# Attention steps in another order, statistics by tile, two transposes a step earlier

## The chip, the cores and the metric

The kernel runs on one core of a Trainium2 chip. The metric is the device time of one execution in microseconds. Engines: TensorE (PE, with its weight loads PEld), VectorE (DVE), ScalarE (ACT), GpSimd (POOL), SyncE (SP).

## What is computed

Two layers follow each other on x (8 x 256 tokens of 512) with the context ctx (the same shape):

```
x = x + attention(LN(x), ctx)          # 16 heads of 128, a bias key and a bias value
x = x + attention(LN(x), ctx)          # second set of weights
x = x + gelu(LN(x) @ w_fc1 + b) @ w_fc2 + b
# second layer: x are the latents, keys from [ctx, x], 16 heads of 32, mask on ctx
a = softmax(mask(q k / 32)) v @ out_w + out_b + x
out = gelu(rms(a) @ mlp_w1 + b) @ mlp_w2 + b + x
```

All operands are float32 and every product is made of three passes: each operand is split into a high part (rounded to the matmul type) and a low part (the rest), and hi*hi, hi*lo and lo*hi are added up.

## The kernel before

**Staging.** The batch is worked in two halves of 1024 tokens, each half as two pairs (p = 0, 1) of 512 tokens. Weights come in sets of four groups of 1024 columns (Q, K, V, O; in the MLPs the same space holds w1 and w2). SP loads a group into `w_raw` as soon as it is free, ScalarE makes its high part (`split_hi`, L648), POOL subtracts for the low part (`w_lo_part`, L446; for V also `vrow`, L445).

**Order by hand.** Five instruction streams, one for each engine, walk the same list of segments (`SEGS`, made by `schedule`). TensorE's products go into a ring of four PSUM banks, one job each; a job's letter says what it is: Q, K, V projections; T transposes of normalised probabilities; C context; O output projection; L transposes of layer-normalised rows; Y transposes of ctx; F and G the two MLP layers; X transposes of x. The order of the jobs in a segment (`STEP`, `late_step`, `LAST`, `PRO`, `MLP_...`) gives each its bank, and `ring_free` and `ring_full` count in that order, so each engine must drain the banks in it. A job waits until the job four places earlier is drained.

**A step.** An inner step (`STEP`, L56) works one weight set for one pair; the loop body is a p=1 and a p=0 step. ScalarE writes the high part of each result (`hi_of`, L658 and L660), VectorE the low part (`lo_of`, L884 and L886). V goes through a staging buffer of two slots (`stage_v`, L897; ScalarE L665; POOL's subtraction L463, `tmp_done`), and so do the LN rows (`stage_ln`, L908). Scores go to two PSUM buffers: VectorE takes the row maximum (L917) and scales it (L919), ScalarE makes the exponential (L670), VectorE the reciprocal of the sum (L923), POOL multiplies (`norm`, L479). Score j waits for the exponentials of j-2. A step's T jobs use the probabilities of the step before. The order is Q0 Q1 K0 K1 T0 T1 V0 C0 T2 T3 V1 C1, scores 0 and 1, O0 O1, score 2, O2, score 3, O3. Only p=0 steps split weights: ScalarE splits WQ after Q, WK and WO after K, ahead of the T split, and WV behind the scores.

**Where LN sits.** A late step (`late_step`, three in each half) brings the LN of the next phase in: statistics of a pair's four tiles (L926, L932), `rstd_of` in POOL (L457, L459), `normalise` (L956; L954 in the second MLP), four L transposes behind C1, and Q behind the first two outputs. `pro` starts each half, `last` ends the second attention, `mlp_in` has the LN of pair 1 inside the first MLP set, `mlp_ctx` (first half only) transposes the next half's ctx, `l1` is the second layer's attention and ends with the LN of the second MLP. `add_row` (L964) adds the bias row to the residual.

## Time and profile before

| | us |
|---|---|
| median of three runs | 3686.86 (3685.98 to 3691.48) |
| the profiled execution | 3688.14, its span 3686.3 |
| busy TensorE / VectorE / ScalarE / POOL | 3449.7 / 1947.9 / 1706.0 / 1356.1 |
| mean granted TensorE clock | 0.979 of full speed (2.4 GHz; the lower level is 1.2) |

In a timeline row the first number is the start in us from the span's start, the second the length, and in brackets stands how long the engine had been idle and who ended that. All products stand under L1251 (scores are told by their tile), all transposes under L1271. The stretches chosen below begin and end with the first matmul of a segment: 6.31 is the start of `pro`, 67.68 and 584.98 late steps with p=0, 543.06 one with p=1, 692.53 an inner p=1 step and 722.69 the p=0 step behind it, 1030.59 the last inner step with `last`, 1805.69 `mlp_ctx` with the second `pro`. Rows that are not shown repeat these: there are 28 inner p=1 and 28 inner p=0 steps, two late steps of each of the three kinds and two `last`.

### The profile page before, as it was taken

How to read it: one execution, taken by the hardware profiler on the slowest of the kernel's cores; microseconds unless marked ns; L12 is line 12 of the kernel's file. 1: busy time of each engine (PE TensorE's matmuls, PEld its weight loads, DVE VectorE, ACT ScalarE, POOL GpSimd, SP SyncE). 2: the span in 40 equal slices, each digit the busy share in tenths (PEclk: the TensorE clock that was granted, in tenths of full speed). 3: DMA queues.
4: the chain of work that ended last, by engine and by line, in shares of the span. 5: the costliest groups of instructions: out<-in, count | busy, mean ns of one | idle time of the engine just before them, and what ended most of it. 6: DMA issues, size and time to landing. Idle time of an engine off the chain costs nothing. (4 is left out here: it accounts for less than half of the span.)

```text
span 3686.3 us, 56168 instructions
## 1 busy us (share of the span) xinstructions
PE 3449.7 (94%) x19904; PEld 2960.0 (80%) x19904; DVE 1947.9 (53%) x3568; ACT 1706.0 (46%) x3681; POOL 1356.1 (37%) x1454
## 2 busy tenths in 40 slices
PE   6999998999989999989979999989999899999899
PEld 5788887888878878877868888878888688788777
DVE  4444455444453378884244444554444534888742
ACT  3444443444433377773324444434444333777632
POOL 3334344343433244343233333343333322543421
PEclk8999999999999999999989999999999999999999
DMA  2101010010101211112111111101111112111111
GB/s 100 50 26 51 26 51 29 26 51 26 51 26 56 78 27 38 24 34 81 60 63 49 31 46 31 46 29 43 35 40 37 32 55 73 31 38 24 41 58 37
DMA packets 65814, 161.46 MB, mean 44 GB/s; under 512 B 21456, under 2 KB 21456, under 8 KB 64656
## 3 DMA queue, kind: packets, MB, share of 16 engines
q1 hardware_dynamic: 59136, 135.77, 12.0%
q0 software_dynamic: 6544, 23.91, 2.5%
q8 instruction: 83, 1.36, 0.2%
q14 instruction: 51, 0.42, 0.0%
HBM read 138.68 MB, written 8.39 MB: 40 GB/s over the span
## 5 line engine op out<-in xcount | busy, mean ns | idle before, releaser
L1251 PE MATMUL ring<-w_hi,arena 128*128 128x512 f32 x2176 | 730.2, 399 | 28.3 <-DVE arena L886 17.7
L446 POOL TENSOR_TENSOR w_lo<-w_raw,w_hi 128x1024 fp32r<-128x1024 f32 (+1 forms) x224 | 501.6, 2248 | 647.9 <-ACT w_hi L648 647.9
L479 POOL TENSOR_SCALAR probs<-probs,rc 128x256 f32<-128x256 f32 (+1 forms) x768 | 417.8, 560 | 469.0 <-DVE rc L923 468.5
L670 ACT ACTIVATE probs<-scores,nms 128x257 f32<-128x257 f32 (+1 forms) x768 | 411.1, 543 | 313.6 <-DVE nms L919 310.4
L1251 PE MATMUL ring<-hT_hi,w_hi 128*128 128x512 f32 (+1 forms) x1280 | 483.2, 378 | 47.6 <-POOL hT_lo L463 47.2
L1251 PEld LDWEIGHTS ring<-w_hi,arena 128*128 128x128 f32 x2176 | 409.1, 188 | 132.7 <-DVE arena L886 29.9
L1251 PE MATMUL ring<-hT_lo,w_hi 128*128 128x512 f32 (+1 forms) x1280 | 479.8, 375 | 0.0
L1251 PE MATMUL ring<-hT_hi,w_lo 128*128 128x512 f32 (+1 forms) x1280 | 479.6, 375 | 0.0
L886 DVE SCALAR_TENSOR_TENSOR arena<-ring,pa,arena 128x512 fp32r<-128x512 f32 x256 | 191.4, 749 | 491.4 <-ACT arena L660 491.4
L913 DVE TENSOR_TENSOR res<-ring,res 128x512 f32<-128x512 f32 x416 | 286.0, 690 | 304.5 <-PE ring L1251 300.7
L1251 PE MATMUL ring<-w_lo,arena 128*128 128x512 f32 x1088 | 427.9, 393 | 0.0
L660 ACT ACTIVATE arena<-ring,pa 128x512 fp32r<-128x512 f32 x256 | 176.3, 689 | 501.7 <-PE ring L1251 501.7
L1271 PE MATMUL ring<-ident,probs 128*128 128x128 f32 x2352 | 326.2, 285 | 63.0 <-DVE probs L956 22.4
L884 DVE TENSOR_TENSOR arena<-ring,arena 128x512 fp32r<-128x512 f32 x512 | 328.8, 682 | 63.0 <-ACT arena L658 62.7
L463 POOL TENSOR_TENSOR arena<-tmp,arena 128x512 fp32r<-128x512 f32 x160 | 206.2, 1289 | 412.5 <-ACT arena L665 412.5
L1251 PE MATMUL ring<-w_hi,cT_hi 128*128 128x256 f32 x1152 | 338.4, 294 | 17.9 <-DVE arena L1173 8.5
L917 DVE TENSOR_REDUCE nm<-scores 128x2 f32<-128x514 f32 (+1 forms) x384 | 333.7, 869 | 38.6 <-PE scores L1489 21.8
L1271 PEld LDWEIGHTS ring<-ident,probs 128*128 128x128 f32 x2352 | 271.9, 145 | 97.5 <-POOL probs L479 25.1
L1251 PE MATMUL ring<-w_lo,cT_hi 128*128 128x256 f32 x1152 | 326.7, 284 | 0.0
L1251 PE MATMUL ring<-w_hi,cT_lo 128*128 128x256 f32 x1152 | 326.4, 283 | 0.0
L1251 PEld LDWEIGHTS ring<-hT_hi,w_hi 128*128 128x128 f32 x1280 | 247.1, 193 | 94.7 <-POOL hT_lo L463 31.5
L648 ACT ACTIVATE w_hi<-w_raw 128x1024 fp32r<-128x1024 f32 x208 | 216.4, 1049 | 214.9 <-PE ring L1251 214.3
(97 smaller groups left out, 6273.8 us busy)
## 6 DMA issues: line engine op xcount, KB each, us to landing
w_raw<-wsets SPq DMA_DIRECT2D x208, 512.0 KB, 3.6
vr_raw<-vrows SPq DMA_DIRECT2D x52, 256.0 KB, 3.8
arena<-arena POOLq DMA_DIRECT2D x32, 256.0 KB, 3.1
res<-x SPq DMA_DIRECT2D x16, 256.0 KB, 3.8
latents<-res POOLq DMA_DIRECT2D x4, 1024.0 KB, 4.8
arena<-arena POOLq DMA_DIRECT2D x32, 128.0 KB, 2.2
res<-latents POOLq DMA_DIRECT2D x4, 1024.0 KB, 6.0
out<-res SPq DMA_DIRECT2D x16, 256.0 KB, 2.0
```

The lines of the kernel that those rows point to most:

```text
L446: ins = g.tensor_tensor(W[1][:, lo:lo + width], w_raw[:, lo:lo + width], f32(W[0][:, lo:lo + width]), ALU.subtract)
L463: g.tensor_tensor(dst_lo, src, f32(dst_hi), ALU.subtract).then_inc(tmp_done, 1)
L479: ins = g.tensor_scalar(dst[:, q, :], dst[:, q, :], rc[:, j, q:q + 1], 1.0, ALU.mult, ALU.mult)
L648: a_.activation(W[0][:, c], w_raw[:, c], ACT.Copy).then_inc(w_hi[grp], 1)
L660: ins = a_.activation(dst, src, ACT.Identity, bias=bias)
L670: ins = a_.activation(dst[:, q, :], S[sp][:, q, 0:width], ACT.Exp, bias=nms[:, j, q:q + 1], scale=scale, accum_out=rsum[:, j, q:q + 1])
L884: ins = v_.tensor_tensor(dst_lo, src, f32(dst_hi), ALU.subtract)
L886: ins = v_.scalar_tensor_tensor(out=dst_lo, in0=src, scalar=bias, in1=f32(dst_hi), op0=ALU.add, op1=ALU.subtract)
L913: v_.tensor_tensor(res[:, tile, :], ring[s.bank(e)][:, :], res[:, tile, :], ALU.add).then_inc(ring_free, 1)
L917: v_.tensor_reduce(nm[:, j, :], S[sp][:, :, 0:width], AX.X, ALU.max).then_inc(nm_done, 1)
L1251: ins = t_.matmul(dst, lhs[a], rhs[b], start=(k == 0), stop=(k == n - 1))
L1271: ins = t_.transpose(bank[:, c * P:(c + 1) * P], src, ident[:, :])
```

## The change

- Inner step: the order becomes Q0 Q1 K0 T0 T1 K1 C0 T2 T3 V0 C1 V1, then score 0, O0, score 1, O1, score 2, O2, score 3, O3. In p=0 ScalarE splits WO after Q0, WQ between V0 and C1, WK after V1, WV after the second exponential; POOL's subtractions go V0, WQ, V1, WK, WV.
- Late step: same front; the L transposes follow C1, then V1, O0, O1, Q0, Q1, scores 0 and 1, O2, score 2, O3, score 3. Statistics: three tiles first, the fourth behind the T split. `add_row` is taken apart and goes between the outputs and Q's split.
- Second attention: the last pair of inner steps leaves the loop; its p=0 step (`STEP_AHEAD`) takes the first two transposes of `last` behind score 3, and three of the four tile statistics. POOL normalises probabilities 0 and 1 there ahead of WV. `last` has its four outputs behind the L transposes.
- `pro`: in the first half statistics and normalise stand around K, the L transposes come ahead of V0, and V1 between scores 1 and 2. In the second half x's statistics and the normalise move into `mlp_ctx`, and L comes first. `mlp_ctx` alternates F and Y jobs.
- Second layer: the first two F jobs of the second MLP move from the end of `l1`, ahead of its last two output jobs, to `mlp_in`.

The streams of the five engines are changed alike; the diff, cut to its core:

```diff
-STEP = Q[:2] + K[:2] + T[:2] + [V[0], C[0]] + T[2:] + [V[1], C[1]] + O
+AHEAD = each("T", 1, 2)
+BODY = K[:1] + T[:2] + [K[1], C[0]] + T[2:] + [V[0], C[1]]
+STEP = Q[:2] + BODY + [V[1]] + O
+STEP_AHEAD = Q[:2] + BODY + [V[1]] + O[:3] + AHEAD + O[3:]
 
 
 def late_step(p):
-    return (K[:2] + T[:2] + [V[0], C[0]] + T[2:] + [V[1], C[1]] + each("L", p) + O[:2] + Q[:2] + O[2:])
-
-
-LAST = T[:2] + [C[0]] + T[2:] + [C[1]] + O[:2] + each("L", 0) + O[2:]
-PRO = each("Y", 0) + K[:2] + [V[0]] + each("Y", 1) + [V[1]] + each("L", 0) + Q[:2]
-PRO_NEXT = K[:2] + V[:2] + each("L", 0) + Q[:2]
+    return BODY + each("L", p) + [V[1]] + O[:2] + Q[:2] + O[2:]
...
+LAST = [C[0]] + T[2:] + [C[1]] + each("L", 0) + O
+PRO = each("Y", 0) + K[:2] + each("L", 0) + [V[0]] + each("Y", 1) + Q[:2] + [V[1]]
+PRO_NEXT = each("L", 0) + K[:2] + [V[0]] + Q[:2] + [V[1]]
...
-MLP_CTX = F0 + each("Y", 0) + F1 + G0 + each("Y", 1) + G1J
+Y0, Y1 = each("Y", 0), each("Y", 1)
+MLP_CTX = ([e for pair in zip(F0, Y0) for e in pair] + [F1[0]] + G0 +
+           [F1[1], Y1[0], F1[2], Y1[1], F1[3], Y1[2], Y1[3]] + G1J)
...
-    return plan + [("c", u, G1 - 1)] + each("L", 0) + [("x", u, 1)] + F0[:2] + [("o", u, 0), ("o", u, 1)]
+    return plan + [("c", u, G1 - 1)] + each("L", 0) + [("x", u, 1), ("o", u, 0), ("o", u, 1)]
...
+                put(1, Seg("step", STEP, h, n + HP - 2, phase=a, p=1, scores=B_STEP))
+                put(1, Seg("step", STEP_AHEAD, h, n + HP - 1, phase=a, p=0, scores=B_STEP))
+                ahead = segs[-1][1][0]
+                put(1, Seg("last", LAST, h, n + HP - 1, phase=2, p=1, src=ahead))
...
                 if s.h == 0:
                     split_lo(WK, s.n)
+                    rstd_of(0, ln_of(s, 0), EPS_LN)
                     split_lo(WV, s.n)
-                rstd_of(0, ln_of(s, 0), EPS_LN)
+                ln_lo(s, 0)
...
-                if p == 0:
-                    if not s.late:
-                        split_lo(WQ, n + 1)
-                    split_lo(WK, n + 1)
-                v_lo(s, i, 1 - p, 1)
                 if s.late:
                     ln_lo(s, 1 - p)
-                    if p == 0:
+                elif p == 0:
+                    split_lo(WQ, n + 1)
+                v_lo(s, i, 1 - p, 1)
+                if p == 0:
+                    split_lo(WK, n + 1)
+                    if s.ahead():
+                        norms(s, i, 0, range(2))
+                    split_lo(WV, n + 1)
+                    if s.late:
                         split_lo(WQ, n + 1)
-                if p == 0:
-                    split_lo(WV, n + 1)
-                if s.late and p == 0:
-                    next_phase(s.h, s.phase)
...
+                if s.kind == "mlp_ctx":
+                    rstd_of(0, (s.h + 1) * LN_HALF, EPS_LN)
...
-                    q_hi(s, i)
+                    q_hi(s, i, (0,))
                     if p == 0:
-                        split_hi(WQ, n + 1)
-                k_hi(s, i)
-                if p == 0:
-                    split_hi(WK, n + 1)
-                    act.wait_ge(ring_free, s.begin(i) + 4)
-                    split_hi(WO, n)
...
+                        split_wo(s, i)
+                    q_hi(s, i, (1,))
+                k_hi(s, i, 0)
...
                 for t in range(2):
                     hi_of(s, i, T[t], apt[0][:, t, :])
...
-                v_hi(s, i, 1 - p, 0)
+                if s.late and p == 0:
+                    split_hi(WO, n, False)
+                k_hi(s, i, 1)
                 hi_of(s, i, C[0], ac[0][:, 0, :], pc[:, 0:1])
...
-                v_hi(s, i, 1 - p, 1)
+                v_hi(s, i, 1 - p, 0)
+                if p == 0:
+                    split_hi(WK if s.late else WQ, n + 1)
                 hi_of(s, i, C[1], ac[0][:, 1, :], pc[:, 1:2])
...
+                v_hi(s, i, 1 - p, 1)
+                if p == 0:
+                    act.wait_ge(ring_free, s.job(K[1], i) + 5)
+                    copy_pa(n + 1)
+                    split_hi(WK, n + 1)
+                exps_of(s, i, 0)
+                exps_of(s, i, 1)
+                if p == 0:
                     act.wait_ge(ring_free, s.job(V[1], i) + 5)
                     split_hi(WV, n + 1)
+                exps_of(s, i, 2)
+                if s.ahead():
+                    for t in range(2):
+                        hi_of(s, i, AHEAD[t], apt[0][:, t, :])
+                exps_of(s, i, 3)
...
                 if s.h == 0:
                     transposed(s, "Y", 0, cT)
+                    x_stats(0)
+                else:
+                    dve.wait_ge(ph_ld, 32 * (s.h * PHASES + s.phase + 1))
+                    stage_ln(s, 0)
...
+                    for t in range(3):
+                        tile_stats(q, t)
...
+                t_lo(s, i, 0)
+                t_lo(s, i, 1)
+                if s.late:
+                    tile_stats(q, 3).then_inc(st_done, 1)
+                    aggregate(q, ln)
...
+                    stage_v(s, i, V[1], n + p)
                     dve.wait_ge(ring_free, s.job(O[0]) + 4)
                     add_out(s, i, O[0], p * TP)
+                    add_row(q, ln, (0,))
                     add_out(s, i, O[1], p * TP + 1)
...
+                    add_row(q, ln, (1,))
+                    q_lo(s, i, (0,))
+                    ins = add_row(q, ln, (2, 3))
+                    if q == 1:
+                        ins.then_inc(ph_used, 1)
+                    q_lo(s, i, (1,))
+                    nmax(b[0], 0, 0, SEQ + 1, SCALE0)
+                    nmax(b[1], 1, 1, SEQ + 1, SCALE0)
                     add_out(s, i, O[2], p * TP + 2)
...
+                stage_v(s, i, V[1], n + p)
+                dve.wait_ge(ring_free, s.job(V[1], i) + 5)
+                nmax(b[0], 0, 0, SEQ + 1, SCALE0)
+                add_out(s, i, O[0], p * TP)
+                stats_behind(s, 0)
+                nmax(b[1], 1, 1, SEQ + 1, SCALE0)
+                recip(b[0], 0)
+                add_out(s, i, O[1], p * TP + 1)
+                stats_behind(s, 1)
+                recip(b[1], 1)
+                nmax(b[2], 2, 0, SEQ + 1, SCALE0)
+                add_out(s, i, O[2], p * TP + 2)
+                recip(b[2], 2)
+                nmax(b[3], 3, 1, SEQ + 1, SCALE0)
+                if s.ahead():
+                    for t in range(2):
+                        lo_of(s, i, AHEAD[t], apt[0][:, t, :], apt[1][:, t, :])
+                    stats_behind(s, 2)
+                add_out(s, i, O[3], p * TP + 3)
+                recip(b[3], 3)
+
+            def stats_behind(s, t):
+                if s.ahead():
+                    dve.wait_ge(ring_free, s.job(O[t]) + 5)
+                    tile_stats(0, t)
...
+                        if s.kind == "mlp_ctx" and e == ("G", 1, 0):
+                            x_stats(s.h + 1)
+                        if s.kind == "mlp_ctx" and e == ("G", 1, 2):
+                            normalise(0, (s.h + 1) * LN_HALF, False)
...
+                scores(s.score(0), 0)
+                scores(s.score(1), 1)
+                v_job(s, None, 0, 1)
                 pe.wait_ge(ring_free, s.job(Q[1]) + 5)
-                for j in range(B_STEP):
-                    scores(s.score(j), j)
+                scores(s.score(2), 2)
+                scores(s.score(3), 3)
...
-                k_jobs(s, i, q)
+                if s.late and s.phase == 0 and s.h == 0:
+                    pe.wait_ge(ring_free, s.begin() + 3)
+                k_job(s, i, q, 0)
                 p_transposes(s, i, 0)
                 p_transposes(s, i, 1)
-                if p == 1:
-                    pe.wait_ge(w_lo[WV], n + 2)
-                proj_v(s, i, V[0], [(cT, q * TP), (cT, q * TP + 1)])
+                k_job(s, i, q, 1)
                 pe.wait_ge(ring_free, s.job(T[1], i) + 5)
                 pe.wait_ge(tmp_done, s.stage0(i) + 2)
                 context(s, i, 0, p)
...
+                if p == 1:
+                    pe.wait_ge(w_lo[WV], n + 2)
+                v_job(s, i, q, 0)
                 pe.wait_ge(ring_free, s.job(T[3], i) + 5)
                 context(s, i, 1, p)
...
                 if s.late:
                     ln_transposes(s, q, ln_of(s, q))
+                    v_job(s, i, q, 1)
...
+                v_job(s, i, q, 1)
+                pe.wait_ge(ring_free, s.job(K[1], i) + 5)
+                scores(b[0], 0)
+                if p == 0:
+                    pe.wait_ge(w_lo[WO], n + 1)
+                pe.wait_ge(ring_free, s.job(C[1], i) + 5)
+                output(s, i, 0)
+                scores(b[1], 1)
+                output(s, i, 1)
+                scores(b[2], 2)
                 output(s, i, 2)
-                if s.late:
-                    scores(b[2], 2)
-                else:
-                    scores(b[3], 3)
+                scores(b[3], 3)
+                if s.ahead():
+                    p_transposes_ahead(s, 0)
+                    p_transposes_ahead(s, 1)
                 output(s, i, 3)
```

## Rows read from the trace of the kernel before

**Rows 1.** Waits of TensorE: who waited for whom, us in total, times, longest.
```profile
PE ring L1251 <- POOL hT_lo L463: 47.2, 12, 6.1
PE ring L1251 <- DVE arena L884: 33.9, 32, 1.9
...
PE ring L1271 <- DVE probs L956: 22.4, 7, 11.1
...
PE ring L1271 <- POOL probs L479: 16.5, 12, 5.6
...
PE ring L1271 <- DVE probs L954: 9.7, 4, 4.5
```

**Rows 2.** Busy time by stretch: start:end length, engines (instructions), clock, DMA share, GB/s.
```profile
6.31:67.68 61.37, 36.17 (x168) 31.22 (x169) 24.15 (x42) 16.10 (x33) 18.66 (x16) 0.79 0.34 118
67.68:111.95 44.27, 35.74 (x202) 30.08 (x201) 26.10 (x48) 18.17 (x42) 22.79 (x17) 0.94 0.11 33
692.53:722.69 30.16, 29.90 (x186) 26.73 (x184) 14.85 (x30) 12.14 (x30) 12.09 (x18) 1.00 0.09 26
722.69:754.12 31.43, 30.18 (x186) 26.80 (x185) 14.61 (x28) 14.37 (x34) 10.58 (x8) 1.00 0.17 50
543.06:584.98 41.92, 35.76 (x202) 30.08 (x201) 22.55 (x44) 14.49 (x33) 17.48 (x22) 0.92 0.06 20
584.98:630.93 45.95, 36.47 (x203) 30.82 (x201) 27.28 (x48) 16.95 (x36) 22.72 (x17) 0.93 0.13 37
1030.59:1091.58 60.99, 46.27 (x266) 39.92 (x264) 31.08 (x57) 23.64 (x49) 23.57 (x24) 0.90 0.13 39
1805.69:1900.52 94.83, 75.33 (x361) 62.42 (x360) 34.45 (x59) 30.19 (x53) 24.12 (x19) 0.90 0.27 89
```

**Rows 3.** Timeline of TensorE around an inner p=0 step: start, us, work, [idle before <-releaser].
```profile
656.93 0.88 PE L1251 MATMUL scores<-arena 128*128 128x258 f32 x6
...
659.02 0.88 PE L1251 MATMUL scores<-arena 128*128 128x258 f32 x6
...
661.12 0.39 PE L1251 MATMUL ring<-hT_hi,w_hi 128*128 128x512 f32 x1
...
672.01 1.03 PE L1271 MATMUL ring<-ident,probs 128*128 128x128 f32 x8
672.80 0.36 PE L1251 MATMUL ring<-w_hi,cT_hi 128*128 128x256 f32 x1
...
676.91 1.66 PE L1251 MATMUL ring<-arena 128*128 128x256 f32 x12 [0.99 <-DVE arena L884]
...
679.21 0.36 PE L1251 MATMUL ring<-w_hi,cT_hi 128*128 128x256 f32 x1
...
682.16 1.59 PE L1251 MATMUL ring<-arena 128*128 128x256 f32 x12
683.58 1.61 PE L1251 MATMUL scores<-arena 128*128 128x258 f32 x12
685.45 0.50 PE L1251 MATMUL ring<-w_hi,arena 128*128 128x512 f32 x1 [0.26 <-DVE arena L886]
```

**Rows 4.** Timeline of ScalarE in that step: the split of two transposes.
```profile
674.79 1.07 ACT L658 ACTIVATE arena<-ring 128x512 fp32r<-128x512 f32 x2
```

**Rows 5.** Timeline of VectorE, late p=0 step of the second attention: one score scaling.
```profile
626.60 2.41 DVE L919 TENSOR_SCALAR nms<-nm 128x2 f32<-128x2 f32 x1
```

**Rows 6.** Timeline of POOL at the same time: one weight subtraction.
```profile
626.60 2.38 POOL L446 TENSOR_TENSOR w_lo<-w_raw,w_hi 128x1024 fp32r<-128x1024 f32 x1
```

**Rows 7.** Part 5 of the page: group xcount | busy, mean ns | idle before, releaser.
```profile
L670 ACT ACTIVATE probs<-scores,nms 128x257 f32<-128x257 f32 (+1 forms) x768 | 411.1, 543 | 313.6 <-DVE nms L919 310.4
...
L463 POOL TENSOR_TENSOR arena<-tmp,arena 128x512 fp32r<-128x512 f32 x160 | 206.2, 1289 | 412.5 <-ACT arena L665 412.5
...
L648 ACT ACTIVATE w_hi<-w_raw 128x1024 fp32r<-128x1024 f32 x208 | 216.4, 1049 | 214.9 <-PE ring L1251 214.3
```

**Rows 8.** Timeline of VectorE in the first late step: the normalise of four tiles.
```profile
83.93 2.73 DVE L956 TENSOR_SCALAR probs<-res,mv,rstd 128x512 f32<-128x512 f32 x4
```

More of the change, by code:

```diff
@@ L144, in set, with ahead @@
         return self.n if i is None else i + self.n
+    def ahead(self):
+        return AHEAD[0] in self.order
     def outputs_after(self, name):
@@ L187, in schedule @@
             put(1, Seg("step", late_step(1), h, n, phase=a, p=0, late=True, scores=B_STEP))
-            put(HP - 1, Seg("step", STEP, h, n, phase=a, p=1, scores=B_STEP),
+            put(HP - 1 - a, Seg("step", STEP, h, n, phase=a, p=1, scores=B_STEP),
                 Seg("step", STEP, h, n + 1, phase=a, p=0, scores=B_STEP))
@@ L200, in schedule @@
         n = n0 + SET_MLP2
-        put(1, Seg("mlp_in", MLP_IN2, h, n, phase=4))
+        put(1, Seg("mlp_in", MLP_IN, h, n, phase=4))
         put(FG - 2, Seg("mlp", MLP_MID, h, n + 1, phase=4))
@@ L706, in pro @@
                     split_hi(WV, s.n)
-                k_hi(s, None)
+                if s.h:
+                    ln_hi(s, 0)
+                for hd in range(2):
+                    k_hi(s, None, hd)
+                if s.h == 0:
+                    ln_hi(s, 0)
                 v_hi(s, None, 0, 0)
@@ L1002, in pro @@
                 k_lo(s, None, 1)
+                if s.h == 0:
+                    normalise(0, ln, False)
+                    dve.wait_ge(ph_ld, 32 * (s.h * PHASES + s.phase + 1))
+                    stage_ln(s, 0)
                 stage_v(s, None, V[0], s.n)
@@ L1043, in step @@
                     normalise(q, ln, False)
-                stage_v(s, i, V[1], n + p)
+                stage_v(s, i, V[0], n + p)
                 c_lo(s, i, 1)
+                b = [s.score(j, i) for j in range(B_STEP)]
                 if s.late:
@@ L1130, in mlp_in @@
                         gelu_lo(s, None, e)
-                        if e == ("F", 0, 2 if second else 1):
+                        if e == ("F", 0, 1):
                             normalise(1, ln + 1, second)
@@ L1296, in p_transposes, with p_transposes_ahead @@
                 transposes(s, i, T[j], [p0[:, j, q, kt * P:(kt + 1) * P] for kt in range(2) for q in range(2)])
+            def p_transposes_ahead(s, j):
+                pe.wait_ge(p_done, s.score(j) + 1)
+                transposes(s, None, AHEAD[j], [p0[:, j, q, kt * P:(kt + 1) * P] for kt in range(2) for q in range(2)])
             def context(s, i, hd, buf):
@@ L1313, in q_jobs, with k_job, v_job @@
                     proj_t(s, i, Q[hd], wq, hd, hT, pair(q))
-            def k_jobs(s, i, q):
-                for hd in range(2):
-                    proj_t(s, i, K[hd], wk, hd, cT, pair(q))
+            def k_job(s, i, q, hd):
+                proj_t(s, i, K[hd], wk, hd, cT, pair(q))
+            def v_job(s, i, q, v):
+                proj_v(s, i, V[v], [(cT, q * TP + 2 * v), (cT, q * TP + 2 * v + 1)])
             def pro(s):
@@ L1419, in mlp @@
+                context(s, None, 1, 1)
+                ln_transposes(s, 0, ln_of(s, 0))
+                pe.wait_ge(ring_free, s.job(C[1]) + 5)
+                for t in range(TP):
+                    output(s, None, t)
             def mlp(s, i):
```

217 lines of the change are left out of this document (87 added, 130 removed).

## Prediction

> **What bounds the kernel now.** I read four views in this order. The waits of TensorE come first: it waits little in all, and mostly for other engines at the places where a loop of steps begins or ends [rows 1]. So TensorE's own queue sets the time, and an edit is worth what it takes out of the gaps in that queue. The busy times by stretch come second: two inner steps of the loop, and the stretches in which layer normalisation and attention meet [rows 2]. The reader should set the first number of each row (the length) against what TensorE's work alone would take. The third view gives that work, from the starts in an undisturbed step [rows 3]: Q0, Q1, K0 and K1 run from 661.12 to 672.01, 10.89 us, or 2.72 each; a pair of transposes takes 0.79, V 2.95 (679.21 to 682.16), C 1.42 (to 683.58), one score job with one output job 2.09 (656.93 to 659.02). A step has four Q/K jobs, two pairs of transposes, two V, two C, four scores, four outputs: 10.89 + 1.58 + 5.90 + 2.84 + 8.36 = 29.6 us. Against this the inner p=1 step takes 30.16 and the inner p=0 step 31.43 [rows 2]. The excess has two places: C waits for the split of the transposes (0.99 shown, in p=0 alone), and the first output waits for C1's split (0.26 shown, in both) [rows 3]; a gap costs somewhat more than shown, since the last matmul before it is drawn with its pipelined end. In p=0 ScalarE starts the split at 674.79 [rows 4], though the transposes ended at 673.04 [rows 3]: two weight splits stand ahead of it in its queue. The fourth view, the timelines around the scores, shows the cost that speaks against the change (below).
>
> **The change part by part.** Times go against the profiled execution, 3688.1 us (span 3686.3, some 2 us around it); the median of the three runs, 3686.9, lies 1.2 below it.
>
> Inner steps. K1 now stands between the first transposes and C0, V0 between the second and C1, V1 between C1 and the scores, and scores and outputs alternate. Under K1 (2.72) both transposes are split: two splits in ScalarE take 1.07 [rows 4], VectorE follows within about 1.3, so they end some 0.3 us before C0 is due; the weight splits have left that place. C1's split lies under V1 (2.95). In p=1 nothing is late: 28 steps fall from 30.16 to 29.6, **15.7 us**. In p=0 three weight subtractions of POOL move towards the scores. Each is 2.38 us, and the small scaling of the score maxima (L919), which otherwise takes under 0.2, took 2.41 when it was issued beside one: it ended as POOL's instruction ended [rows 5, 6]. By this I follow the new order from the start of S0. V1's subtraction in POOL, 1.29 [rows 7], and the first scaling are both one instruction behind V1's staging; with POOL first the scaling is done at 3.1, the two exponentials (0.54 each) [rows 7] at 4.1, and S2 is due after two scores and two outputs, at 4.2. POOL goes on with WK (2.38); the second scaling is issued in it and comes free at 5.4, its exponentials end at 6.4, and S3 is due at 6.3. So S3 waits 0.1 to 0.3, and I put p=0 at 29.9: 26 steps save 1.53, **39.8 us**. Bounds: no wait at all (8 more saved), or both S2 and S3 a whole subtraction late at times (1.5 a step, 39 given back).
>
> The Trainium skill, page "SBUF — State Buffer", section "Who interferes with whom", says that VectorE and GpSimd share one port pair, held for a whole instruction, so that the second to issue blocks fully; it names scalar operations in the two-port modes and additions of two SBUF operands. That speaks against this change, which puts both kinds beside POOL's subtractions. The trace agrees as far as the 2.41 us go [rows 5, 6]; the sum would move only if POOL won every time, which is the third rival.
>
> Late steps (LN of the next phase inside). TensorE's work is 29.6 + 1.6 for four more transposes, 31.2; rows 2 show 44.27, 41.92 and 45.95. Statistics are now taken per tile ahead of and between the splits, C1's output is covered by the LN transposes, V1 and two outputs cover the LN splitting. That splitting is a chain over two buffers: four POOL subtractions of 1.29 with staging and split between, some 6.9 us; V1 and two outputs are 2.95 + 2.76 = 5.7 of it, but it starts only after C1's split, in p=0 behind a weight split of 1.05 [rows 7]. I get 3.5 us of waits ahead of Q in the two later kinds, 7 in the first (VectorE enters it 5 us late: staging of V1, two prow additions and two maxima come after the scores). The row additions and the second scaling then meet POOL's WK, WV, WQ subtractions (2.38 each): 2.8 us more at S2 and S3 in p=0, 0.9 in p=1, where POOL is free. New lengths: 40.9, 35.5, 37.5. Each occurs in both halves of the batch: 2 x 3.4 + 2 x 6.4 + 2 x 8.4 = **36.4 us**. Bounds: a third less or more.
>
> End of the second attention. The last p=0 step and the final step took 60.99 [rows 2], for 41.1 of work. Two of the four transposes now come into the step ahead, which ends the wait for POOL's normalising (5.6) [rows 1], but their split waits for the last maximum, which is blocked by WV's subtraction: 2.9 of idle time. T2, T3 and C1 wait about 3 more, the LN chain of 6.9 follows C1's split directly, with four outputs under it. The granted clock was 0.90 in this stretch [rows 2], so TensorE spent a part of it at the lower level, and it idles there still; I add 2.5 for that. 51.5 us, 2 x 9.5 = **19 us**; 0 if the wait only moves to the split, 25 if the clock stays up.
>
> Start. 61.37 for 24.4 of work, clock 0.79 [rows 2]. The statistics now follow the first context transposes; the normalise (2.73 for four tiles) [rows 8] sits behind K, and the wait of 11.1 [rows 1] becomes about 5. V0, the other context transposes and V1 go under LN splitting and Q's split. Q still waits for WQ's subtraction, 3.9. I get 45.6: **15.8 us** (12 to 18).
>
> Turn from half to half. 94.83 for 68.2 of work [rows 2]. x's statistics and normalise move behind second-layer outputs of the last MLP set; outputs of pair 0 come 9 us earlier by the interleaved order, so x lands before it is asked for; K and V cover LN splitting. I find 1 to 2 us of waits left, 69.9: **24.9 us** (20 to 26).
>
> Second MLP of each half. The last output pair of the small attention comes ahead of all four F jobs, so the four tile statistics are ready earlier against F; the wait of 4.5 for the normalised rows [rows 1] shrinks to about 1: 2 x 3.5 = **7 us** (3 to 8). The wait ahead of F stays: it is POOL's LN subtractions, and x's subtraction stands behind them in the same queue.
>
> Moves at nothing: the raw weight loads are freed later by up to 20 us, yet each is wanted a pair of steps (60 us) on; the statistics instructions are as many as before.
>
> Sum: 15.7 + 39.8 + 36.4 + 19 + 15.8 + 24.9 + 7 = 158.6. 3688.1 - 158.6 = 3529.5.
>
> **Rivals.** First, the inner steps give nothing: what C's wait loses comes back as S2 and S3 waiting for scalings behind POOL. 55.5 given back, 3585 us. For: the 2.41 us [rows 5]. Against: exponentials of S0 end before S2 is due. Second, the stretches between the loops save half (103.1 / 2 given back, 3581): the LN chain is POOL's serial work, 47.2 us of waits in 12 places [rows 1], and no part of it is shortened. Third, slower: in every inner p=0 step POOL keeps the port for V1, WK, vrow and WV in a row, some 6.8 us, all of it ahead of the scalings and on TensorE's path. The step then takes 36.4, 5.0 above today's, 26 x 5.0 = 130 lost against 118.8 gained elsewhere: 3699. It decides from 4.6 above today's step. Against it: VectorE got in between two POOL instructions wherever both were queued, as the 2.41 ended with the one instruction. Fourth, the change doesn't do what it says, as if TensorE's gaps were all hidden waits of its own making: 3687; the named releasers in [rows 1] speak against.
>
> **How the numbers follow.** Forecast 0.76, first rival 0.10, second 0.09, third 0.03, fourth 0.02. The predicted time is the forecast's, 3530. Its bounds alone give 3505 to 3560; with the first two rivals the range reaches 3590, and 0.05 of rivals and the far ends of the rest stay out. Faster by over 0.2% (about what a measurement of this kernel can tell from no change): 0.95; within: 0.02; slower: 0.03.
>
> **What would show it.** Inner steps of 29.6 and 29.9 in the busy times by stretch, with no gap at C and at the first output; L919 near 1.3 and 2.4 us in p=0; late steps near 41, 36 and 38; the 11.1 us wait gone to 5; the clock at 1.00 over the turn of the halves. The forecast falls if S2 or S3 shows idle time of over a microsecond in inner p=0 steps, or if the transposes' split still ends after K1.

## Result and the profile after

The changed kernel takes 3543.9 us (median of four runs, 3541.2 to 3544.5), 0.9608 of the kernel before, with a 95% interval of 0.9591 to 0.9624. That is 144 us faster; 3530 was predicted, 14 us less. The profiled execution has a span of 3542.1 us, 144.2 below that of before, and the rest of this section accounts for these 144.2.

The first part of the page after. Before, TensorE was busy for 3449.7 of 3686.3 us:

```profile
PE 3417.3 (96%) x19904; PEld 2934.4 (83%) x19904; DVE 2056.3 (58%) x3568; ACT 1708.3 (48%) x3681; POOL 1365.9 (39%) x1454
```

TensorE's idle time fell from 236.6 to 124.8 us, its busy time by 32.4 with the same 19904 matmuls. The lower busy time goes with the clock: the mean granted clock rose from 0.979 to 0.987, so the time at the lower level, half of full speed, fell from (1 - 0.979) x 2 x 3686, some 155 us, to some 90, and half of that difference is about the 32.

The waits of TensorE after the change, which answer to [rows 1] (who waited for whom, us in total, times, longest):

```profile
PE scores L1318 <- ACT probs L684: 14.3, 32, 3.2
PE ring L1318 <- POOL arena L613: 13.6, 2, 6.9
...
PE ring L1318 <- DVE arena L918: 8.5, 6, 2.2
...
PE ring L1338 <- DVE probs L990: 6.2, 4, 4.6
...
PE ring L1318 <- DVE tmp L942: 5.8, 6, 2.6
...
PE ring L1318 <- POOL hT_lo L473: 3.4, 7, 0.9
```

The 47.2 us behind POOL's norm subtractions have become 3.4 (L473), the 22.4 behind the normalise 6.2, longest 4.6 where it was 11.1 (L990), and the 33.9 of C behind its split 8.5 (L918; 32 waits have become 6, none of them in an inner step). The scores wait for exponentials (L684) more often than before, when this came to 7.9 us in 9 waits. New in the list are two waits of up to 6.9 behind one subtraction of POOL (L613).

Busy time by stretch after, in the order of [rows 2] (columns as there): start, first late step, late p=1, late p=0, inner p=1, inner p=0, end of the second attention, turn of the halves:

```profile
6.12:50.44 44.32, 32.30 (x169) 28.76 (x169) 21.73 (x43) 15.29 (x30) 15.29 (x11) 0.85 0.49 164
50.44:88.69 38.25, 33.43 (x203) 28.01 (x202) 29.50 (x51) 17.89 (x39) 28.09 (x26) 1.00 0.07 20
508.28:543.27 34.99, 32.87 (x201) 28.08 (x200) 26.53 (x50) 13.81 (x32) 16.70 (x21) 1.00 0.07 23
543.27:579.58 36.31, 32.61 (x202) 28.16 (x201) 27.34 (x48) 16.89 (x35) 24.54 (x21) 1.00 0.08 20
639.54:669.39 29.85, 29.85 (x185) 26.59 (x184) 17.66 (x32) 11.34 (x28) 10.50 (x17) 1.00 0.09 26
669.39:699.49 30.10, 29.93 (x185) 26.57 (x184) 15.63 (x28) 15.21 (x34) 12.33 (x10) 1.00 0.17 53
968.93:1018.68 49.75, 44.84 (x265) 38.32 (x264) 32.51 (x57) 23.70 (x49) 24.70 (x24) 0.97 0.15 48
1736.66:1807.49 70.83, 69.54 (x362) 58.51 (x360) 32.18 (x60) 29.05 (x50) 21.29 (x14) 1.00 0.36 120
```

Set against [rows 2], and with the same stretches of the other half, the terms are:

| term | predicted, us | measured, us |
|---|---|---|
| inner p=1, 28 steps | 15.7 | 9.1 |
| inner p=0, 26 steps | 39.8 | 33.4 |
| late steps, 6 | 36.4 | 40.7 |
| end of the second attention, 2 | 19 | 24.2 |
| start | 15.8 | 17.1 |
| turn of the halves | 24.9 | 24.0 |
| second MLP of each half with the small attention ahead of it | 7 | -8.7 |
| first MLP behind the second attention (not priced) | 0 | 4.2 |
| sum | 158.6 | 144.0 |

The 0.2 that is left lies ahead of the first matmul. Six terms came out within 7 us of their price; one has the wrong sign. The next two fences show where: before, then after, in each the first unit of the small attention in both halves, and then the stretch from its norm's first transposes to the first job of F1 (columns as in [rows 2]).

```profile
1279.06:1341.26 62.20, 57.58 (x356) 47.69 (x357) 47.59 (x86) 45.36 (x97) 33.31 (x38) 0.92 0.19 56
3112.05:3174.31 62.26, 57.64 (x356) 48.04 (x356) 47.62 (x86) 45.36 (x97) 33.25 (x38) 0.92 0.19 56
1652.46:1692.66 40.20, 29.26 (x128) 23.90 (x129) 21.72 (x36) 13.00 (x21) 16.36 (x14) 0.87 0.22 66
3485.45:3525.59 40.14, 29.21 (x128) 23.91 (x129) 21.72 (x36) 13.01 (x21) 16.35 (x14) 0.87 0.21 66
```

```profile
1203.59:1271.71 68.12, 63.07 (x357) 52.82 (x357) 48.16 (x86) 45.62 (x97) 33.42 (x38) 0.82 0.18 51
2965.64:3029.60 63.96, 58.71 (x357) 49.13 (x357) 47.97 (x86) 45.52 (x97) 33.37 (x38) 0.89 0.19 55
1582.97:1623.60 40.63, 30.48 (x129) 24.43 (x129) 21.77 (x36) 13.01 (x21) 16.71 (x14) 0.83 0.19 65
3340.88:3381.39 40.51, 30.64 (x129) 24.53 (x129) 21.78 (x36) 13.00 (x21) 16.82 (x14) 0.87 0.19 65
```

The second stretch, which the edit was to shorten, is 0.4 us longer in each half. The first unit lost 5.9 and 1.7 us, and the change doesn't touch its code: VectorE, ScalarE and POOL work the same time within 0.6 us, but TensorE is busier by 5.5 and 1.1 us at a lower clock (0.82 and 0.89, not 0.92). 7.6 + 0.8 of the 8.7 lie here.

Last, two places in the inner steps. The timeline of p=0, with POOL's subtraction of WK, the second score scaling, and S3 (start, us, work, [idle before <-releaser]):

```profile
693.74 2.40 POOL L456 TENSOR_TENSOR w_lo<-w_raw,w_hi 128x1024 fp32r<-128x1024 f32 x1
...
694.38 1.78 DVE L953 TENSOR_SCALAR nms<-nm 128x2 f32<-128x2 f32 x1
...
697.27 0.98 PE L1318 MATMUL scores<-arena 128*128 128x258 f32 x6 [0.17 <-ACT probs L684]
```

and of p=1, with POOL's subtraction of V1, the first scaling, and ScalarE's wait for it:

```profile
662.64 1.30 POOL L473 TENSOR_TENSOR arena<-tmp,arena 128x512 fp32r<-128x512 f32 x1 [3.05 <-ACT arena L679]
...
662.70 1.27 DVE L953 TENSOR_SCALAR nms<-nm 128x2 f32<-128x2 f32 x1
...
664.00 0.48 ACT L684 ACTIVATE probs<-scores,nms 128x257 f32<-128x257 f32 x1 [1.43 <-DVE nms L953]
```

C and the first output no longer wait in them. What is left is a scaling that ends with POOL's instruction, in both kinds of step.

### The profile page after: what moved, and what is told of

It reads as the page before. It is cut to its first block, busy times and chain, and to the rows that moved or that the text cites. A ratio compares the mean times of both kernels' runs of the same rounds, so it can differ in the third digit from the quotient of the medians.

```text
span 3542.1 us, 56011 instructions
## 1 busy us (share of the span) xinstructions
PE 3417.3 (96%) x19904; PEld 2934.4 (83%) x19904; DVE 2056.3 (58%) x3568; ACT 1708.3 (48%) x3681; POOL 1365.9 (39%) x1454
## 4 chain that ended last, share of the span: by engine, by line
PE 82%; DVE 10%; ACT 3%; POOL 3%; issue 2%; ACTq 0%; DVEq 0%; POOLq 0%
PE ring L1318 68%; PE ring L1338 6%; PE scores L1318 4%; PE ring L1590 3%; DVE arena L1242 3%; DVE nms L953 2%; DVE nm L951 2%; PE scores L1571 1%; PE scores L1573 1%; POOL hT_lo L473 1%; ACT probs L684 1%; POOL probs L489 1%; DVE res L947 1%; POOL arena L473 1%; DVE arena L918 1%
## 5 line engine op out<-in xcount | busy, mean ns | idle before, releaser
L1318 PE MATMUL ring<-w_hi,arena 128*128 128x512 f32 x2176 | 738.7, 399 | 29.1 <-POOL arena L613 13.6
L473 POOL TENSOR_TENSOR arena<-tmp,arena 128x512 fp32r<-128x512 f32 x160 | 210.7, 1317 | 892.2 <-ACT arena L679 892.2
L684 ACT ACTIVATE probs<-scores,nms 128x257 f32<-128x257 f32 (+1 forms) x768 | 412.2, 542 | 257.2 <-DVE nms L953 252.0
L1318 PE MATMUL ring<-hT_hi,w_hi 128*128 128x512 f32 (+1 forms) x1280 | 474.2, 370 | 7.2 <-POOL hT_lo L473 3.4
L1318 PE MATMUL ring<-hT_lo,w_hi 128*128 128x512 f32 (+1 forms) x1280 | 471.7, 369 | 0.0
L1318 PE MATMUL ring<-hT_hi,w_lo 128*128 128x512 f32 (+1 forms) x1280 | 471.5, 368 | 0.0
L918 DVE TENSOR_TENSOR arena<-ring,arena 128x512 fp32r<-128x512 f32 x512 | 328.6, 681 | 8.3 <-ACT arena L672 8.2
L679 ACT ACTIVATE arena<-tmp 128x512 fp32r<-128x512 f32 x160 | 101.3, 633 | 410.2 <-DVE tmp L931 410.2
```

Source lines behind the costliest of these rows:

```text
L473: g.tensor_tensor(dst_lo, src, f32(dst_hi), ALU.subtract).then_inc(tmp_done, 1)
L684: ins = a_.activation(dst[:, q, :], S[sp][:, q, 0:width], ACT.Exp, bias=nms[:, j, q:q + 1], scale=scale, accum_out=rsum[:, j, q:q + 1])
L918: ins = v_.tensor_tensor(dst_lo, src, f32(dst_hi), ALU.subtract)
L1318: ins = t_.matmul(dst, lhs[a], rhs[b], start=(k == 0), stop=(k == n - 1))
```

## Experiments

**What made the inner p=0 step shorter: the order of the jobs, or ScalarE's queue?** First the weight splits go back ahead of the transposes' split.

```diff
@@ ScalarE, step @@
-                    q_hi(s, i, (0,))
-                    if p == 0:
-                        split_wo(s, i)
-                    q_hi(s, i, (1,))
+                    q_hi(s, i)
                 k_hi(s, i, 0)
+                if p == 0 and not s.late:
+                    split_hi(WQ, n + 1)
+                    split_wo(s, i)
```

> The changed kernel (3544 us) with one thing put back: in the inner p=0 steps ScalarE's splits of WQ and WO stand again right ahead of the split of the first transposes. The order of TensorE's jobs stays as changed. Theory (the place of the weight splits in ScalarE's queue made C wait in p=0): the split of T0 and T1 starts two splits of 1.04 us later, 0.75 of which is slack under K1, so C0 waits about 1.2 us again, p=0 goes from 30.1 to 31.3, 28 steps: 3578 us (3570 to 3590). Rival (K1 under the split is enough cover by itself, wherever the weight splits stand): p=0 stays within 0.2 of 30.1 and the time within 5 us of 3544.

Measured: 3591.0 us, ratio 0.9714 (0.9697 to 0.9732). Timeline of ScalarE and TensorE in a p=0 step: two weight splits, the split of T0 and T1, C0:

```profile
694.46 1.05 ACT L662 ACTIVATE w_hi<-w_raw 128x1024 fp32r<-128x1024 f32 x1
...
695.50 1.05 ACT L662 ACTIVATE w_hi<-w_raw 128x1024 fp32r<-128x1024 f32 x1
...
696.45 1.07 ACT L672 ACTIVATE arena<-ring 128x512 fp32r<-128x512 f32 x2
...
698.58 1.69 PE L1318 MATMUL ring<-arena 128*128 128x256 f32 x12 [1.12 <-DVE arena L918]
```

C0 waits 1.12 us, and the p=0 step is 31.50 long: the whole gain of p=0 is gone, as the theory had it. The inner steps and the two steps ahead of the final one lose 39.5 us together, where 34 was expected. The rest of the excess over 3578 is clock loss elsewhere (the first late step is 43.53 long, at clock 0.92, in this run, 38.25 in the changed kernel's).

Then the converse: the old order of jobs, the splits where the change has them.

```diff
-STEP = Q[:2] + BODY + [V[1]] + O
+PLAIN = K[:2] + T[:2] + [V[0], C[0]] + T[2:] + [V[1], C[1]]
+STEP = Q[:2] + PLAIN + O
```

> The changed kernel with the converse put back: in the inner steps the jobs stand in the old order (K0 K1 T0 T1 V0 C0 T2 T3 V1 C1, scores and outputs in pairs), but ScalarE's weight splits keep their new places. Theory (in p=0 the weight splits were what C waited for, the order of jobs covers C1's split): no wait at C0, the first output waits about 0.3 again in both kinds; p=1 from 29.85 to 30.16, p=0 from 30.1 to 30.3, 3557 us (3550 to 3564). Rival (the order of jobs carries the whole gain of the inner steps): p=0 back at 31.4, p=1 at 30.2, 3590 us (3580 to 3598).

Measured: 3587.4 us, ratio 0.9706 (0.9689 to 0.9724); p=1 at 30.17, p=0 at 31.40. Timeline of a p=0 step: POOL's subtraction of WK, the first scaling, S2:

```profile
709.07 2.40 POOL L457 TENSOR_TENSOR w_lo<-w_raw,w_hi 128x1024 fp32r<-128x1024 f32 x1 [0.68 <-ACT w_hi L663]
...
709.49 2.01 DVE L963 TENSOR_SCALAR nms<-nm 128x2 f32<-128x2 f32 x1
...
712.61 0.97 PE L1333 MATMUL scores<-arena 128*128 128x258 f32 x6 [0.70 <-ACT probs L685]
```

C0 indeed didn't wait, and the first output waits 0.27 us again, so the theory's half on the weight splits holds. But its number fell: the wait came back at S2, behind a scaling of 2.01 us beside the subtraction that the moved splits had sent towards the scores. That is the mechanism of the first rival. The rival of this run has the right number for another reason. In p=0 neither part gains anything alone; both together gain 1.3 us a step.

**Does alternating scores and outputs gain?**

```diff
@@ TensorE, step (VectorE: nmax(b[1]) back ahead of add_out(O[0])) @@
                 scores(b[0], 0)
+                scores(b[1], 1)
                 ...
                 output(s, i, 0)
-                scores(b[1], 1)
                 output(s, i, 1)
```

> The changed kernel with scores and outputs in pairs again (S0 S1 O0 O1) in the inner steps, all else as changed. Theory (alternation gains nothing by itself: S2 is due equally long after S0, and S3 is due 1.4 us later after S1 than when alternating): the wait of 0.2 to 0.3 us at S3 in p=0 goes, p=0 from 30.1 to 29.9, 3538 to 3544 us. Rival (alternation spreads VectorE's and ScalarE's work and is a part of the gain): 0.3 us or more per step come back, 3560 us or more.

Measured: 3538.9 us, ratio 0.9576 (0.9562 to 0.9590). Inner p=1 and p=0 by stretch:

```profile
637.47:667.29 29.82, 29.82 (x185) 26.60 (x184) 16.30 (x31) 11.44 (x29) 9.27 (x17) 1.00 0.10 28
667.29:696.95 29.66, 29.66 (x186) 26.67 (x184) 15.40 (x28) 14.87 (x34) 13.49 (x10) 1.00 0.18 51
```

p=0 becomes 0.44 us shorter, more than the theory's 0.2: alternation alone costs 12.3 us in the 26 steps, and as S3 no longer waits, it is S3 that was due too soon after S1. p=1 hardly moves. The steps ahead of the final one take some 1 us longer each.

**Is what is left of the inner steps the scaling behind POOL?**

```diff
@@ ScalarE, exps (VectorE's scaling left out for these scores) @@
+                if scale == SCALE0:
+                    act.wait_ge(nm_done, b + 1)
+                    a_.activation(nms[:, j, :], nm[:, j, :], ACT.Copy, scale=-scale).then_inc(nmax_done, 1)
                 act.wait_ge(nmax_done, b + 1)
```

> The changed kernel with the small scaling of the score maxima made by ScalarE (one copy with a factor ahead of the two exponentials), not by VectorE, in the attention steps. Theory (in the inner steps what is left over the sum of the jobs is the scaling standing behind one POOL subtraction: 1.27 us at the first score in p=1, 1.78 at the second in p=0, and S2 and S3 wait for the exponentials behind them): p=1 falls from 29.85 to 29.65, p=0 from 30.1 to 29.7, together 28 x 0.2 + 26 x 0.4 = 16 us; 3530 us (3522 to 3538). Rival (ScalarE's queue of weight splits delays the exponentials as much, or the jobs of p=1 take 29.85 by themselves): p=1 stays at 29.85, p=0 at 30.0 to 30.2.

Measured: 3522.8 us, ratio 0.9542 (0.9529 to 0.9555). Inner p=1 and p=0 by stretch:

```profile
639.70:669.34 29.64, 29.64 (x186) 26.65 (x185) 14.35 (x26) 12.24 (x33) 9.85 (x17) 1.00 0.10 29
669.34:699.00 29.66, 29.66 (x186) 26.66 (x185) 14.22 (x24) 15.72 (x39) 13.00 (x10) 1.00 0.17 52
```

Both kinds of step come to the sum of their jobs, as forecast to 0.05 us, and VectorE's busy time in p=1 falls by 3.3. So the blocked scaling was all that the inner steps had left, in p=1 too. The late p=0 steps became 3.2 us longer each (36.3 to 39.5), a part of it at the lower clock; what the moved scaling has in this was not separated.

**The end of the small attention.** Small letters are jobs of that attention: o its output projections, x the split of a context. o0 waits 6.9 us in each half for x's subtraction (L613), which stands behind four norm subtractions in POOL's queue.

```diff
-    return plan + [("c", u, G1 - 1)] + each("L", 0) + [("x", u, 1), ("o", u, 0), ("o", u, 1)]
+    return plan + [("c", u, G1 - 1), ("x", u, 1)] + each("L", 0) + [("o", u, 0), ("o", u, 1)]
```

> The changed kernel with the split of the last context (x of unit 7) put ahead of the layer norm at the end of the small attention, so that its outputs o0 and o1 can run under the norm's splitting. Theory (o0 waits 6.9 us in each half because its subtraction stands behind the norm's four in POOL's queue): o0 starts about 2 us after the last transposes, F0 waits in its place and starts about 0.6 later than o0 does now; o0 and o1 (5.7 us at the lower clock) go from the path in both halves: 3533 us (3529 to 3539). Rival (the clock's loss moves to F0 and F1, and only 1.4 us a job is saved): 3539 to 3543. Rival (the norm's chain is delayed as much): within 2 us of 3544.

Measured: 3536.5 us, ratio 0.9569 (0.9554 to 0.9583). The stretch from the norm's transposes to F1, 40.6 and 40.5 long, became 37.5 and 37.6: 6 us together, not 10. F0 waits 3.0 us for the norm's splitting and takes 5.5 us at the lower clock, where it took 2.9. So the first rival holds: the outputs are off the path, the lower clock falls on F0. The total alone would have fitted the theory, too (3529 to 3539); the stretch decides.

The other wait is at G0, behind the norm's staging. VectorE's timeline in the changed kernel, ending with that staging:

```profile
1610.27 2.49 DVE L999 TENSOR_TENSOR res<-res,prow 128x512 f32<-128x512 f32 x4
1612.68 1.52 DVE L942 TENSOR_SCALAR tmp<-ring,lnp 128x512 f32<-128x512 f32 x2
```

Four row additions stand ahead of it. They go behind the first two stagings:

```diff
@@ VectorE, mlp_in @@
-                        if e == ("F", 0, 3) and second:
-                            dve.wait_ge(lat_ld[0], 16 * (s.h + 1))
-                            add_row(0, ln)
                     if kind == "L":
                         stage_ln_tile(s, e)
+                        if k == 1 and second:
+                            dve.wait_ge(lat_ld[0], 16 * (s.h + 1))
+                            add_row(0, ln)
```

> The changed kernel with one move: in the second MLP of each half VectorE's four row additions to the reloaded rows (0.69 us each) stand behind the first two of the norm's stagings, not ahead of them. From the norm's first transposes at the end of the small attention to the first job of F1 it takes 40.2 us before the change and 40.6 after it. Theory (the wait of 4.5 us for the normalised rows did shrink to 0.5, as forecast, but the staging behind these row additions is the next thing late, and G0 waits 2.6 us for it, with the lower clock behind it): the wait at G0 falls under 0.5, the stretch is 36 to 38 us in both halves. Rival (the staging waits for POOL's norm chain anyway): 40 us or more.

Measured: 3536.2 us, ratio 0.9588 (0.9575 to 0.9601). The stretch in both halves:

```profile
1584.44:1621.09 36.65, 28.91 (x128) 23.07 (x129) 21.67 (x36) 13.01 (x21) 18.96 (x14) 0.91 0.23 72
3349.00:3385.59 36.59, 29.13 (x128) 23.22 (x129) 21.68 (x36) 13.01 (x21) 19.12 (x14) 0.86 0.23 72
```

4 us a half, in the theory's range. The longest wait for the staging in this run is 0.2 us.

**The first unit of the small attention.** Is its loss a fixed cost of the change, or the clock's? First the changed kernel again.

> The changed kernel again, unchanged, beside the next three. Theory (the first unit of the small attention and the first late step take a time that depends on when the clock falls at their waits, not on their code): the stretch from the start of the small attention to its second unit, 68.1 us in the first half and 64.0 in the second of the first profile, lies somewhere between 62 and 69 in this one, with the same waits in it; all other stretches within 0.3 us of the first profile. Rival (these are fixed costs of the change): again 68.1 and 64.0 within 0.3.

Measured: 3549.1 us, ratio 0.9627 (0.9614 to 0.9640). First unit in both halves:

```profile
1206.36:1273.14 66.78, 61.53 (x357) 51.42 (x357) 48.16 (x86) 45.73 (x97) 33.34 (x38) 0.85 0.18 52
2967.28:3034.31 67.03, 61.72 (x356) 51.62 (x356) 48.15 (x86) 45.73 (x97) 33.37 (x38) 0.85 0.18 52
```

68.1 and 64.0 became 66.8 and 67.0, with the same code; the first late step took 40.6 where it had taken 38.25. In the ten profiles that share this code (before, the changed kernel twice, and seven experiments) the first unit lies between 62.2 and 68.4 us, so the kernel before was at the short end in both halves.

The lower clock does not come behind waits alone. The next rows are from the first half of the changed kernel's first profile, then the same scores and projections in the kernel before:

```profile
1203.60:1215.00 11.40, 11.40 (x95) 11.40 (x96) 7.92 (x13) 6.16 (x12) 4.60 (x4) 1.00 0.58 185
1215.00:1222.00 7.00, 6.97 (x29) 5.30 (x28) 4.77 (x9) 4.88 (x10) 2.09 (x3) 0.76 0.01 2
```

```profile
1290.50:1296.50 6.00, 5.99 (x34) 4.32 (x33) 4.77 (x9) 4.86 (x10) 1.27 (x1) 1.00 0.01 3
```

TensorE was busy throughout and the clock fell all the same (0.76). In ten of the twenty halves of those ten profiles it fell at this place, with no wait of TensorE over 0.25 us in the 10 us ahead of it. Why it does so stays open.

Then throwaway matmuls in the waits:

```diff
@@ TensorE, small attention @@
+            def throwaway(s, e, count):
+                bank = fill(s, None, e)
+                for _ in range(count):
+                    t_.matmul(bank[:, :], wv[0][:, 0, 0:P], hT[0][:, 0, pair(1)], start=True, stop=True)
...
+                        if (u, i) in ((0, 2), (0, 7)):
+                            throwaway(s, ("t", 0, 2 * i - 4), 8 if i == 2 else 4)
                         pe.wait_ge(exp_done, s.score(head) + 1)
...
+                        if (u, i) in ((0, 0), (0, 10)):
+                            throwaway(s, e, 3)
```

> The changed kernel with 18 throwaway matmuls (128x512, 0.23 us each, into a bank that the next transposes overwrite) in the four waits of the first unit of the small attention, in each half: 8 and 3 at the first wait for exponentials and the transposes behind it, 4 and 3 at the second. Nothing is left out. Theory (TensorE is granted the lower clock behind those waits because it stands still in them): the clock stays at 1.00 from there to the second unit, the stretch from the start of the small attention to its second unit falls from 68.1 and 64.0 us to 62 or less, 3532 us (3526 to 3538). Rival (the clock falls all the same, or the matmuls stand in the way of the scores): the stretch is no shorter, up to 4 us longer in each half: 3544 to 3552.

Measured: 3524.7 us, ratio 0.9564 (0.9550 to 0.9577). First unit in both halves:

```profile
1207.02:1265.62 58.60, 57.23 (x374) 47.57 (x374) 47.31 (x86) 45.20 (x97) 33.27 (x38) 1.00 0.20 60
2954.88:3013.53 58.65, 57.23 (x374) 47.57 (x374) 47.31 (x86) 45.21 (x97) 33.29 (x38) 1.00 0.20 60
```

With 18 matmuls more TensorE is busy 5.8 and 1.5 us less, at clock 1.00, and both halves take the same time. The gain, 9.5 + 5.3 us, is larger than forecast: the unit had lost time to the clock in the kernel before too. It is not sure in every execution: in two of the three later versions that keep these matmuls, one of the halves took 60.1 us at clock 0.97, with the fall that has no wait ahead of it.

**What do the transposes taken ahead bring?**

```diff
-LAST = [C[0]] + T[2:] + [C[1]] + each("L", 0) + O
+LAST = T[:2] + [C[0]] + T[2:] + [C[1]] + each("L", 0) + O
...
-                put(1, Seg("step", STEP_AHEAD, h, n + HP - 1, phase=a, p=0, scores=B_STEP))
+                put(1, Seg("step", STEP, h, n + HP - 1, phase=a, p=0, scores=B_STEP))
```

> The changed kernel with the first two transposes of the final step back in the final step; the statistics by tile and the order of the norm and the outputs stay as changed. The last step and the final step together take 49.75 and 49.96 us in the two halves of the changed kernel. Theory (the transposes taken ahead bring a part of the 24 us gained here, the order of the norm and the outputs the rest): T0 waits about 2.6 us for its normalising behind POOL's subtraction of WV, and the split of T0 and T1 is uncovered before C0, about 2; against that the waits of 2.2 at C0 go: 53 us (52 to 55), 3550 us in all. Rival (the wait only moved from the transposes to their split): 49 to 50.5 us, no difference. Rival (they carry the whole gain): 60 us or more, 3564 us.

Measured: 3560.4 us, ratio 0.9653 (0.9639 to 0.9666). The last two steps, and T0 in the timeline:

```profile
968.45:1022.31 53.86, 47.10 (x266) 40.56 (x264) 32.08 (x57) 23.92 (x49) 24.57 (x24) 0.90 0.15 45
```

```profile
1001.18 0.33 PE L1340 MATMUL ring<-ident,probs 128*128 128x128 f32 x1 [2.64 <-POOL probs L490]
```

The wait at T0 is the 2.6 us forecast, and the stretch 53.9 in both halves: the transposes ahead bring 4 of the 11 to 13 us gained at the end of an attention. The rest lies with the other edits there (the order of norm and outputs, the statistics by tile, the p=0 step's own order), which no run takes apart. The total is 10 us above the forecast, again by the clock in other stretches (a late p=0 step of the second half took 41.0 us, 36.3 in the changed kernel), and so doesn't size this edit; its stretch does.

**Together.** Pairs, x first and the throwaway matmuls; then the row additions and 8 throwaway matmuls ahead of F0; then the scaling by ScalarE in the plain steps.

> The changed kernel with three things together: scores and outputs in pairs in the inner steps (12 us by the steps of that run), the last context's split ahead of the layer norm at the end of the small attention (6 us by its stretches), and the throwaway matmuls in the first unit. Theory (the three lie in different stretches and add): 3544 - 12 - 6 - 8 = 3518 us (3510 to 3526). Rival (the clock gives back elsewhere what it gains here): 3527 to 3535.

Measured: 3514.5 us, ratio 0.9525 (0.9512 to 0.9538): they add.

> Five edits together: pairs of scores and outputs, the last context's split ahead of the norm, throwaway matmuls in the first unit of the small attention, the row additions behind the first two stagings, and 8 more throwaway matmuls ahead of F0 of the second MLP, in its wait of 3.0 us for the norm's splitting. Theory (each has its own stretch; three of them gave 3514): the stretch from the norm's transposes to F1, 37.6 us with the context's split first, falls by 2.5 for the staging and by 2 more where the clock stays up, in both halves: 3514 - 9 = 3505 us (3500 to 3511). Rival (the norm's splitting in POOL's queue now sets F1, whatever comes before): the stretch stays over 36 us, 3511 or more.

Measured: 3507.1 us, ratio 0.9500 (0.9486 to 0.9513), a little over 3505. The stretch from the norm's transposes to F1 is now

```profile
1571.80:1603.23 31.43, 29.07 (x137) 22.66 (x137) 23.82 (x37) 13.14 (x21) 17.40 (x14) 1.00 0.27 84
```

and in the other half 31.44: 9 us less than the changed kernel in each.

> The five edits and, in the plain steps alone, the scaling of the score maxima by ScalarE (the late steps keep it in VectorE: with ScalarE their S3 waited 2.3 us, not 1.4, for the exponentials). Theory (in p=1 only the first scaling behind POOL's subtraction was left): p=1 from 29.84 to 29.64, p=0 stays at 29.65, the two steps ahead of the final one fall by 2 each: 3507 - 5.6 - 4 = 3497 us (3490 to 3503). Rival (with pairs the scaling no longer matters): p=1 at 29.84, 3504 to 3508.

Measured: 3494.5 us, ratio 0.9451 (0.9436 to 0.9466), where the changed kernel has 0.9608 and 0.9627. p=1 takes 29.65, p=0 29.67, the steps ahead of the final one 31.1 where they took 33.5. This version beats both kernels, the one before by 5.5%, the changed one by 1.6% or more.

## Why the prediction was right, and where it was wrong

That the sum misses by only 14.6 us is partly luck: four terms gave 29.6 us less than written, and four others, one of them not priced at all, 15.0 more.

**Inner p=0 steps** (39.8, came 33.4). The mechanism was right: C waited because two weight splits stood ahead in ScalarE's queue (shown by the first experiment), S3 waits 0.17 us behind a scaling held by the WK subtraction, and the step is 30.1 where 29.9 was written. That the second scaling meets WK came as written, at 1.78 us. That the first one is held by V1's subtraction did not: it is issued just ahead of that (at 692.44 us, the subtraction at 692.49) and takes 0.17. What was priced too low is S3's wait behind the second, written as 0.1 to 0.3 us: with the pairs, which do without it, the step is 0.44 shorter.

The section "Who interferes with whom" of the Trainium skill's page "SBUF — State Buffer" says that VectorE and GpSimd share a port pair, which the one that issues first keeps for its whole instruction while the other is blocked. The trace agrees: 1.78, 2.01 and 1.27 us for a scaling that otherwise takes 0.17. The third rival, POOL keeping the port through several instructions, showed nowhere: each of these scalings ended with one instruction of POOL.

**Inner p=1 steps** (15.7, came 9.1). The step that failed is "in p=1 nothing is late". POOL is nearly free in p=1, but its subtraction of V1 follows from the same staging as the first scaling, and the two meet in every p=1 step (1.3 us for the scaling): the prediction had this meeting in p=0, where it doesn't happen, and left it out of p=1, where it does. It costs 0.2 us a step, 28 x 0.2 = 5.6 of the 6.6 missing; the scaling moved to ScalarE gives just that back.

**Late steps, start, turn, end**: sizes within some 5 us each. The named waits shrank as the trace shows (11.1 to 4.6, 47.2 to 3.4), and the clock rose in each of the stretches shown, but apart from the transposes ahead no run takes one of these edits back alone: which edit brought what of the 106 us is read off the rows and not shown. The chain over the norm's two buffers was overpriced (waits ahead of Q of 0.3 where 3.5 was written, and 7 in the first kind), the waits at S3 were near the price (0.7 in p=1, 1.4 to 3.2 in p=0, where 0.9 and 2.8 were written), and a wait of 0.7 to 2.0 of the norm's last transposes for C1's split wasn't seen. The 24.2 at the end of the attentions beat 19, where 2.5 had been added for the clock: the stretch ran at 0.97, not 0.90. The idle time at the split of the transposes taken ahead, 2.9 in the prediction, came as 2.2 us at C0. The 4.2 us behind it, which were not priced, lie in the first jobs of the first MLP, up to its F1: they took 25.1 and 24.2 us at clock 0.89 and 0.93, and take 22.5 and 22.6 at 1.00. So the first rival (inner steps give nothing) and the second (the stretches between the loops give half) fell, though the mechanism of the first appeared in the second experiment.

**Second MLP of each half** (7, came -8.7). This is the step that failed outright: "the wait of 4.5 for the normalised rows [rows 1] shrinks to about 1: 2 x 3.5 = 7 us". The wait did shrink, to 0.5, but I didn't ask what is late next. It was G0, 2.6 us behind four row additions in VectorE's queue, and G0 then takes 4.6 us where its neighbours take 2.9. And the outputs, which now come ahead of F, wait for x, 6.9 us where F had waited 6.1. I had even written that x's subtraction stands behind the norm's in that queue, and took it for no change. Both waits were shown by moving one thing each, 4 us a half and 3 us a half.

The other 7.6 us lie in a stretch that the change doesn't touch and to which I had given no bounds. The clock there falls behind waits of 2.1 and 1.1 us, in the first half once more without one, and where it falls, and for how long, differs from run to run. The prediction priced the clock only where an edit stood; the right step is to give every stretch that shows waits and a clock under 1 in the trace of before a range of its own, here some 6 us in each half.

## What to carry to other kernels

When a wait is shortened, name the next instruction in the same consumer's path, and read what stands ahead of it in its engine's queue; a move that fills a gap on one engine (weight splits off ScalarE's front) arrives as a long instruction somewhere else (POOL's subtractions at the scores). A tiny VectorE operation on the path to TensorE is priced by the POOL instruction that is issued beside it; giving it to a third engine took that whole price away. Where short waits come in a row, some throwaway matmuls in them can be worth more than the waits themselves.

## What was not expected of the hardware

The granted clock fell to its lower level behind waits of only 1.1 and 2.1 us, and some 15 us into the first unit of the small attention, in half of its passages, with no such wait ahead of it. The same code lost between none and 6.2 us more in one stretch from run to run (62.2 to 68.4 us); 18 matmuls that compute nothing took it to 58.6 at clock 1.00. The section "A second HAM failure mode: psum-queue depth-cycling" of the Trainium skill's page "TensorE: Matmul & The Clock Gate" tells of short idle times between groups of matmuls that make the clock go up and down; these runs agree for the falls behind the waits, and not for those without one. What decides where the clock falls stays open; no run here was made for it.
